# Spiking two-layer MLP: the last tile's normalisation, two pairs' affine passes, the third pass's first product steps and the last stores are placed anew

## The edit

Four things are changed. The ScalarE normalisation of the last tile (index 15), two pieces after each of the first six results of the last three tiles, moves to the second half of the tile before these (tile 12), two pieces a result. The two affine passes of the hidden pairs 0 and 1 of tile 0, and the neuron steps and spikes behind them, come one result later than before; the other pairs keep their places. For tile 0 alone, the third pass's last step of two pairs is cut into two steps of one pair each. The last tile's stores are cut by output chunk: chunks 0 and 1 are stored for each time step once both are added up, and chunk 2 for each time step when it is ready.

```diff
+SCALED = [f + (4 if q < 2 else 3) for q, f in enumerate(FINAL)]
...
+            def store_last(t, k0, k1):
+                g = pair_of(G - 1)
+                sp.dma_start(out[t, g * PAIR:(g + 1) * PAIR, :, :].rearrange("b (p k) n -> p b k n", k=KC)[:, :, k0:k1, :],
+                             resid[:, (G - 1) % RESIDS, t * PAIR:(t + 1) * PAIR, k0:k1, :]).then_inc(last_stored, 16)
+
+            sp.wait_ge(g2_read, G * KC - 1)
+            for t in range(T):
+                store_last(t, 0, KC - 1)
             for t in range(T):
                 sp.wait_ge(final_read, t + 1)
-                store_result(G - 1, t)
+                store_last(t, KC - 1, KC)
             for r in range(RESIDS):
-                sp.wait_ge(stored[r], 16 * T * len(range(r, G, RESIDS)))
+                sp.wait_ge(stored[r], 16 * T * len(range(r, G - 1, RESIDS)))
+            sp.wait_ge(last_stored, 16 * 2 * T)
...
                     if s < LAST - 1:
                         normalise(s + 2, m)
-                    elif m < HC // 2:
-                        normalise(s + 2, 2 * m)
-                        normalise(s + 2, 2 * m + 1)
+                    else:
+                        normalise(s + 2 + m // (HC // 2), 2 * m % HC)
+                        normalise(s + 2 + m // (HC // 2), 2 * m % HC + 1)
...
             for i in range(END_JOBS):
                 keep_hidden(LAST * HC + i)
-                if i < T * KC // 2:
-                    normalise(G - 1, 2 * i)
-                    normalise(G - 1, 2 * i + 1)
                 for q in range(HP):
                     if i == FINAL[q] + 2:
                         affine2_root(q)
-                    if i == FINAL[q] + 3:
+                    if i == SCALED[q]:
                         scale_hidden(q, 0)
-                    if i == FINAL[q] + 4:
+                    if i == SCALED[q] + 1:
                         scale_hidden(q, 1)
...
-                    if FINAL[q] + 4 <= i < FINAL[q] + 7:
-                        lif2(q, q % 2, 2 * (i - FINAL[q] - 4))
-                        lif2(q, q % 2, 2 * (i - FINAL[q] - 4) + 1)
-                    if i == FINAL[q] + 7:
+                    if SCALED[q] < i < SCALED[q] + 4:
+                        lif2(q, q % 2, 2 * (i - SCALED[q] - 1))
+                        lif2(q, q % 2, 2 * (i - SCALED[q] - 1) + 1)
+                    if i == SCALED[q] + 4:
                         fire2(q, q % 2)
...
             for n in range(G):
-                for q in range(0, HP, 2):
+                for q0, q1 in ((0, 2), (2, 4), (4, 5), (5, 6)) if n == 0 else ((0, 2), (2, 4), (4, 6)):
                     for k in range(2):
-                        ins = second_product(n, k, q, q + 2)
-                        if q + 2 == HP:
+                        ins = second_product(n, k, q0, q1)
+                        if q1 == HP:
                             ins.then_inc(g2_done, 1)
```

More of the change, by code:

```diff
@@ L175, in spiking_mlp @@
         resid_biased = sem("resid_biased")
+        last_stored = sem("last_stored")
         stored = [sem(f"stored{r}") for r in range(RESIDS)]
```

## The computation

```python
def lif(x_seq):                       # over the 4 time steps
    def step(v, x):
        v = v + (x - v) / TAU         # TAU = 1.5
        s = (v >= 1.0)
        return v * (1.0 - s), s
    ...
def batchnorm(x, gamma, beta):        # mean and variance over time, samples and positions
    return gamma * (x - mean) * rsqrt(var + 1e-5) + beta
...
h = batchnorm(groupnorm_per_sample(x), fc2_gamma, fc2_beta)
h = lif(h)
h = einsum('tbcn,hc->tbhn', h, fc1_w) + fc1_b     # 384 -> 1536 channels
h = batchnorm(h, fc1_gamma, fc1_beta)
h = lif(h)
out = x + einsum('tbhn,ch->tbcn', h, fc2_w) + fc2_b   # 1536 -> 384 channels
```

## Where the time went without the edit

| what | value |
|---|---|
| time, median of three runs | 1691.93 us (1691.01 to 1692.2) |
| time of the profiled execution | 1692.59 us |
| its span in the profile | 1690.8 us |
| TensorE matmuls (PE) busy | 1563.0 us (92%) |
| VectorE (DVE) busy | 1383.8 us (82%) |
| ScalarE (ACT) busy | 816.0 us (48%) |
| first product (L795) | 153.6 to 913.9 us |
| second product (L812) | 913.9 to about 1686.6 us |
| highest data rate in one of the 40 slices of the span | 399 GB/s |
| mean granted TensorE clock | 0.983 |

### Profiler output for the unedited kernel

How to read it: one execution, slowest core, us unless ns; L and a number is a source line. 1 busy time by engine, 2 the same in 40 slices (tenths; PEclk the granted TensorE clock), 3 DMA queues, 4 the chain that set the end, 5 groups by cost and what they waited for, 6 DMA issues and landing times.

```text
span 1690.8 us, 22826 instructions
## 1 busy us (share of the span) xinstructions
PE 1563.0 (92%) x9300; PEld 907.3 (54%) x9300; DVE 1383.8 (82%) x2044; ACT 816.0 (48%) x701; POOL 99.8 (6%) x88
## 2 busy tenths in 40 slices
PE   0228999999999999999999999999999999999999
PEld 0114555555555555555555555555555555555555
DVE  6997876777776778897898999988888988888881
ACT  0436555455555545555544645544554455445530
POOL 0130000000000000000000001111111011111110
PEclk9958999999999999999999999999999999999999
DMA  9974666666566666545888599999999999989964
GB/s 363 399 262 180 259 263 252 267 239 235 240 259 262 253 266 250 209 197 224 312 296 281 200 336 303 294 293 285 301 304 313 327 315 288 292 278 298 303 215 146
DMA packets 125929, 459.02 MB, mean 271 GB/s; under 512 B 13568, under 2 KB 15104, under 8 KB 125696
## 3 DMA queue, kind: packets, MB, share of 16 engines
q1 hardware_dynamic: 109072, 421.43, 64.9%
q0 software_dynamic: 16320, 36.13, 12.0%
q10 hardware_dynamic: 432, 0.00, 0.0%
HBM read 264.85 MB, written 192.68 MB: 271 GB/s over the span
## 4 chain that ended last, share of the span: by engine, by line
PE 83%; DVE 11%; SPq 2%; DMA 1%; issue 1%; ACT 1%; DVEq 0%; ACTq 0%
PE psum L812 44%; PE psum L795 38%; DVE mem L549 3%; DVE spikes_mem L428 3%; SPq L187 2%; DMA x_mem<-in_x 1%; PE psum L778 1%; DVE lif_state L623 1%; DVE x_mem L626 1%; DVE spikes_mem L638 1%; DVE h_moments L646 1%; ACT mem L318 0%; DVE tiny L414 0%; SPq L197 0%; DVE x_mem L530 0%
## 5 line engine op out<-in xcount | busy, mean ns | idle before, releaser
L795 PE MATMUL psum<-mem 128*128 128x392 fp8e4 x4512 | 754.4, 329 | 6.0 <-ACT mem L318 3.4
L795 PEld LDWEIGHTS psum<-mem 128*128 128x128 f16 x4512 | 436.8, 97 | 323.5 <-issue 5.6
L549 DVE BATCH_NORM_STATS2 mem<-mem 128x6 f32<-128x392 f32 x768 | 378.0, 555 | 162.3 <-ACT mem L318 154.8
L318 ACT ACTIVATE mem<-psum 128x1568 f32<-128x1568 f32 x188 | 277.6, 1476 | 349.0 <-PE psum L795 342.1
L325 ACT ACTIVATE x_mem<-x_mem,affine 128x1568 f32<-128x1568 f32 x192 | 310.0, 1684 | 45.1 <-DMA x_mem<-h_spill 28.9
L623 DVE SCALAR_TENSOR_TENSOR lif_state<-x_mem 128x784 f32<-128x784 f32 x288 | 269.5, 968 | 71.8 <-ACT x_mem L325 71.7
L626 DVE SCALAR_TENSOR_TENSOR x_mem<-lif_state,x_mem 128x784 f32<-128x784 f32 x288 | 267.7, 968 | 0.6
L812 PE MATMUL psum<-mem,w_hi 128*128 128x392 fp8e4 x1152 | 244.3, 328 | 0.0
L812 PE MATMUL psum<-mem,w_lo 128*128 128x392 fp8e4 x1152 | 244.2, 328 | 0.0
L812 PE MATMUL psum<-spikes_mem,w_hi 128*128 128x392 fp8e4 x1152 | 239.4, 329 | 2.5 <-DVE spikes_mem L638 2.5
L812 PE MATMUL psum<-spikes_mem,w_lo 128*128 128x392 fp8e4 x1152 | 239.2, 329 | 0.0
(11 more groups left out here) (92 smaller groups left out, 378.8 us busy)
## 6 DMA issues: line engine op xcount, KB each, us to landing
h_spill<-mem SPq DMA_DIRECT2D x192, 784.0 KB, 3.7
x_mem<-h_spill SPq DMA_DIRECT2D x96, 1568.0 KB, 12.0
x_mem<-in_x SPq DMA_DIRECT2D x112, 588.0 KB, 11.3
out<-mem SPq DMA_DIRECT2D x64, 588.0 KB, 7.8
mem<-in_x POOLq DMA_DIRECT2D x60, 588.0 KB, 11.4
mem<-in_L_conv_fc_w SPq DMA_DIRECT2D x2, 2304.0 KB, 17.9
mem<-in_x SPq DMA_DIRECT2D x4, 588.0 KB, 13.0
par<-in_L_conv_fc_b ACTq DMA_DIRECT2D x1, 1.5 KB, 3.3
```

The lines of the kernel that those rows point to most:

```text
L318: act.activation(stage[:, j % STAGES, :].rearrange("p (t n) -> p t n", t=T), halves[:, j % 2, :, :], ACT.Copy).then_inc(g1_read, 1)
L549: ins = dve.bn_stats(h_stats[:, m, s * T + t, :], stage[:, j % STAGES, t * PN:(t + 1) * PN])
L795: ins = pe.matmul(halves[:, j % 2, t, :], w[:, k, m * P:(m + 1) * P], spikes1[:, s % SPIKE_RING, k, t * PN:(t + 1) * PN], start=(n == 0), ...
```

## Expected

From 153 us on TensorE was taken to set the end, standing still only three times. The terms -4.2 (third wait with its slow stretch), -0.5, +0.4 and -0.9 sum to -5.2 us, so 1686.7 us, range 1684.3 to 1689.6.

## On the chip

New time over old: 0.9967, so close to no change.

| | kernel before | changed kernel |
|---|---|---|
| time, median | 1691.93 us (1691.01 to 1692.4, 7 runs) | 1686.88 us (1685.87 to 1687.44, 7 runs) |
| ratio | | 0.9967, 95% interval 0.9958 to 0.9976 |
| profiled execution: time, span | 1692.59, 1690.8 us | 1687.44, 1685.6 us |
| TensorE matmuls busy | 1563.0 us | 1560.3 us |
| mean granted clock | 0.983 | 0.985 |

The changed kernel is 0.33% faster, 5.05 us by the medians. All counts of matmuls, activations and vector operations are the same; what changed is when TensorE stands still, at which clock it runs afterwards, and how the last tile's stores are cut.

The account below looks back on a forecast made before the run.

Parts of the forecast that it names:

- third wait of TensorE: Tile 0, before pair 5's spikes: 32 matmuls on pair 4's spikes fill the 2.51 us wait, -2.5 us.
- slow stretch: TensorE at granted clock 0.63 after the second and third waits, about 1.7 us each; the one after the third goes.
- about 4 us ahead of need: Tile 1: its later spikes stay ready about 4 us before TensorE needs them.
- First wait: TensorE's 2.58 us wait for the last tile's spikes: they come only some 0.5 us sooner, -0.5 us.
- Second wait: TensorE's 3.43 us wait, tied to VectorE's factors for pair 2: small gaps in VectorE's work add 0.4 us.
- Tail: End of the span: the last store shrinks from 588 to 196 KB, -0.9 us.
- The way to slower that was named: VectorE's factors for pairs 2 and 3 delayed, each holding up TensorE 3.4 + 1.7 us: 1696.9 us; slower given 0.04.

## Afterwards

### Why the prediction was right

The forecast was 1686.7 us; measured were 1686.88 us, 5.05 us less than before. It added up three waits of TensorE and the last store, and each of these four terms came out with the sign that it was given. The sizes of two, -0.5 and +0.4, were stated without a working, so it is partly luck that they came within 0.02 us.

**Main cause: the third wait of TensorE and the slow clock behind it, 4.36 of the 5.2 us by which the span fell.** TensorE sets the end from 153 us on, so only its waits and its clock count. Before, it waited 2.51 us in tile 0 of the second product for the spikes of the last pair, and then ran for a while at the lower of its two clocks (1.2 GHz): 20 matmuls in 5.02 us, where the usual pace makes that 3.33 us. The prediction said that 32 matmuls on the pair before, ready 10 us earlier, would fill the wait and save the slow stretch with it: 2.5 + 1.7 = 4.2 us. Done alone, this finer order took the kernel from 1691.75 to 1687.33 us, 4.42 us less; with the order of before put back in the changed kernel, it took 1690.40 us in place of 1686.88. In the trace the part behind the second wait is 4.36 us shorter. The lines to read in the changed kernel are the five groups of four matmuls from 935.37 to 938.04 us, each 0.67 us after the other with no idle time named between, where TensorE used to stand still until 937.88 us, and the window that now holds 26 matmuls at a granted clock of 1.00 instead of 17 at 0.63. The prediction also said that the spikes of the next tile would stay about 4 us ahead of need. In the changed kernel the last of them were ready at 980.1 us and their first matmul began at 983.38, so 3.3 us were left, and no new wait came.

**The clock is a term of its own.** With only 8 matmuls put ahead, and nothing else changed in the kernel before, a wait of 1.30 us stayed but the clock held at 1.00; the kernel took 1689.15 us, and of the 2.98 us won in the trace behind the first wait only 1.21 were wait and 1.65 were the clock. So the 1.7 us taken from the slow stretch's matmul count were the right size. Of the 4.36 us measured with the wait gone, 2.51 are wait, 1.69 are clock (5.02 less 3.33), and the 0.16 left, which the prediction's sum didn't hold, are what a wait costs beyond its idle time: the last group of four matmuls ahead of it takes 0.83 us to end, where the next would have followed at 0.67. The Trainium skill says in "TensorE: Matmul & The Clock Gate", "What's actually happening", that the clock has just two states, half and full rate, and that the window in which activity is judged runs freely and isn't reset by the kernel. By that rule waits of like length may end differently. The traces fit that: a wait of 2.58 us kept 1.00 behind it, one of 2.51 us did not. No run here varied the phase of a wait with its length held, so the cause of that difference is argued and not shown.

**First wait: the earlier normalisation.** The prediction said that VectorE's wait for ScalarE (2.63 us before the first neuron step of the last tile) would go, but that almost none of it would reach TensorE, since VectorE's last count before the spikes must follow the seventh result: -0.5 us. The wait of TensorE went from 2.58 to 2.08 us. VectorE's idle time didn't vanish, most of it moved: the changed kernel shows about 0.68 us before each of six counts, waiting for the copy of the result. No run had this part alone. But the wait is 2.58 us in all three traces of kernels without the earlier normalisation and 2.08 us in all three with it, and it stays 2.08 us with the affine passes put back or with the product steps put back.

**Second wait: the later affine passes.** The prediction saw the same work of VectorE ahead of pair 2's factors, with small gaps opened by the move: +0.4 us and the slow stretch kept. The wait went from 3.43 to 3.85 us, and the granted clock behind it was 0.58 in a 4 us window. The gaps are there: with the neuron steps of pair 0 one result later, VectorE begins two counts 0.17 and 0.23 us late, because the copies that they read end only just before, and these 0.40 us are nearly all of the 0.42. With this part alone put back in the changed kernel the wait was 3.43 us again, and the time 1686.44 us, too near 1686.88 for the times alone to tell them apart. It is the one part of the change that costs time, and it is hidden in the total.

**Tail.** Between the start of the last VectorE pass and the end of the span lay 4.15 us before and 3.15 us after, so cutting the last store from 588 to 196 KB saved 1.0 us. The prediction had 0.9, though its own figures, 0.5 us of transfer in place of 1.5, give 1.0. No run had the new stores alone. Over all six traces this tail is 3.99 to 4.15 us with the old stores and 3.15 to 3.18 us with the new, so the saving is 0.8 to 1.0 us. The last store of 196 KB landed 2.0 us after its issue, that of 588 KB 3.1 us after, so most of the time of the small one is a share that doesn't shrink with its size: 392 KB less saved 1.1 us, by which 196 KB would take some 0.55 us, and an estimate of about 1.5 us is left as the fixed share. The Trainium skill, "DMA: Bandwidth & Descriptors", "Anatomy of one DMA — SWDGE (gpsimd) path", puts the fixed share of a transfer issued on GpSimd's path at about 2.0 us, most of it the receipt of the write. These stores are issued by SyncE, and the measurement, which decides, gives the smaller share.

**The way to slower that was named** (VectorE's factors late for pairs 2 and 3, each with a further wait and slow stretch) didn't come about: of the two only pair 2's factors came later, and ScalarE's wait for pair 3's factors is 1.92 us in both kernels and reaches TensorE in neither.

The terms add up to -0.50 + 0.42 - 4.36 - 1.0 = -5.44 us; the spans differ by 5.2 us, as the profiled execution of the changed kernel came to this stretch 0.24 us later. Start-up differs by that much and more from one execution to the next: the first product began between 152.4 and 153.8 us in the six profiles, and the first wait 640.35 us later in each, to 0.01 us. This spread of 1.5 us is larger than each of the three small terms, so they can be read only from the positions behind the start-up.

### What to carry to other kernels

On an engine that is busy 92% of the span, list its few waits and price each with the slow clock that follows it; ready work put ahead of the wait is worth both, and even a part of it may save the clock, as 8 of 32 matmuls did here. Feeding the producer of a late input sooner is worth only what that producer doesn't then wait for on something else: follow its last operation back before counting its idle time as a gain. A change of several parts can hide one that costs; put each back alone.

### What the hardware showed that was not expected

The granted clock doesn't follow the length of a wait alone. Waits of 1.30, 2.08 and 2.58 us were followed by a clock of 1.00, waits of 2.51, 2.72, 3.43 and 3.85 us by a stretch at the lower one; 2.51 and 2.58 us fell on different sides, in one and the same execution. The clock also doesn't fall with the wait but after it: in the kernel before the first two groups of four matmuls behind the third wait took 0.84 and 1.03 us and the next two 1.51 us each.

```profile
938.56 1.03 PE L812 MATMUL psum<-spikes_mem,w_lo 128*128 128x392 fp8e4 x4
939.38 1.51 PE L812 MATMUL psum<-spikes_mem,w_hi 128*128 128x392 fp8e4 x4
940.69 1.51 PE L812 MATMUL psum<-spikes_mem,w_lo 128*128 128x392 fp8e4 x4
942.00 1.06 PE L812 MATMUL psum<-spikes_mem,w_hi 128*128 128x392 fp8e4 x4
```

These four lines, from the timeline of the kernel before, show 20 matmuls (with the group before them) in 5.02 us, where 3.33 us is the rate on both sides.
